# Finishing row 2 in the steps without maxima, and splitting the first scatters around the last row's work

## What was changed

Row 2's chunks are finished in steps 235 to 246 instead of 202 to 217. The choice of experts moves from step 236 to 248, and what follows it by the same 12 steps, so the scatters begin at step 252 instead of 240. Of the 24 scatters 14 stand there as before, 3 stand between the last row's two `scale_heads` and its `normalise_rows`, and 7 behind both `normalise_rows`.

```diff
@@ -55,16 +55,25 @@
 
 INVERT_AT = {(b + 1) * NG * STEPS + 5: b for b in range(B - 1)}
 HEADS_AT = {(b + 1) * NG * STEPS + 8: b for b in range(B - 1)}
-PROJECT_AT = {(c // 2 + 1) * NG * STEPS + (10, 13)[c % 2]: c for c in range(EARLY)}
-TURN2_AT = {(c // 2 + 1) * NG * STEPS + (18, 22)[c % 2]: c for c in range(EARLY)}
-ROUTE_AT = {(c // 2 + 1) * NG * STEPS + (21, 25)[c % 2]: c for c in range(EARLY)}
-CHOOSE_AT = (ALL_UNITS - UNITS - 2 * LEAD) // 2 + 1
+ALONE_AT = (ALL_UNITS - UNITS - 2 * LEAD) // 2
+
+
+def finish_at(in_turn, alone):
+
+    return {alone[c % 2] if c // 2 == B - 2 else (c // 2 + 1) * NG * STEPS + in_turn[c % 2]: c for c in range(EARLY)}
+
+
+PROJECT_AT = finish_at((10, 13), (ALONE_AT, ALONE_AT + 2))
+TURN2_AT = finish_at((18, 22), (ALONE_AT + 6, ALONE_AT + 9))
+ROUTE_AT = finish_at((21, 25), (ALONE_AT + 8, ALONE_AT + 11))
+CHOOSE_AT = ALONE_AT + 13
 COUNT_AT = CHOOSE_AT + 1
 GATE_AT = CHOOSE_AT + 2
 PLACE_AT = COUNT_AT + 2
 SCATTER_AT = PLACE_AT + 1
 TABLE_AT = PLACE_AT + 1
 
+SCATTER_FIRST, SCATTER_NEXT = 14, 17
 S_FIRST, S_MIDDLE = 24, 0
 STREAM = ([("shared", t) for t in range(S_FIRST)]
           + [("routed", j) for j in range(SLOTS[0])]
@@ -692,13 +701,17 @@
                     pool.wait_ge(gated_pool, n_early // TB)
                     pool.wait_ge(zero_rows, 16 * 2 * NG)
                     pool.wait_ge(rows_ready, 1)
-                    for t in PHASES[0]:
+                    for t in range(0, SCATTER_FIRST):
                         scatter(t)
 
             scale_heads(NCH - 2)
             scale_heads(NCH - 1)
+            for t in range(SCATTER_FIRST, SCATTER_NEXT):
+                scatter(t)
             normalise_rows(NCH - 2)
             normalise_rows(NCH - 1)
+            for t in range(SCATTER_NEXT, n_early):
+                scatter(t)
             pool.wait_ge(gate_ready, 2)
             gate_rows(n_early, T)
             pool.wait_ge(gated_pool, n_early // TB + 1)
```

## What the kernel has to compute

```python
x = x + attn(layernorm(x))                      # x: 4 rows x 1024 tokens x 128, 16 heads of 8, softmax
h = layernorm(x).reshape(4096, 128)
gate, expert = top_1(h @ router)                # 8 experts; gate = sigmoid(value)
routed = w2[expert](silu(gate*h @ w1[expert]) * (gate*h @ w3[expert]))
shared = (silu(h @ ws1) * (h @ ws3)) @ ws2
return x + (shared + routed)
```

## Baseline

| | |
|---|---|
| time, median of 3 runs | 871.96 us (871.58 to 876.83) |
| profiled execution, its own time | 873.11 us |
| span of the profile | 871.2 us |
| mean granted TensorE clock | 0.995 |
| PE, DVE, ACT, POOL busy | 95%, 83%, 78%, 21% |
| chain that ended last | PE 45%, DVE 29%, issue 12%, ACT 6%, POOL 5% |

### Profiler output for the unedited kernel

How to read it: one execution, slowest core, us unless ns; L and a number is a source line. 1 busy time by engine, 2 the same in 40 slices (tenths; PEclk the granted TensorE clock), 3 DMA queues, 4 the chain that set the end, 5 groups by cost and what they waited for, 6 DMA issues and landing times.

```text
span 871.2 us, 20759 instructions
## 1 busy us (share of the span) xinstructions
PE 831.9 (95%) x8034; PEld 363.4 (42%) x8034; DVE 725.5 (83%) x935; ACT 681.9 (78%) x1339; POOL 184.5 (21%) x360
## 2 busy tenths in 40 slices
PE   6898999999999999999999999999999999999997
PEld 4433222222222322222332222233223299999997
DVE  6799999999999899999989999999993045555545
ACT  3485999999998899999789999988999932444442
POOL 5165000000014000000310000041006705030175
PEclk9899999999999999999999999999999999999999
DMA  5653930202222030223202021300000120022235
GB/s 148 128 136 99 262 63 5 59 24 42 61 62 59 5 60 5 59 46 72 43 4 43 5 42 23 81 7 5 6 5 27 56 65 2 25 87 65 72 101 149
DMA packets 60401, 50.27 MB, mean 58 GB/s; under 512 B 11952, under 2 KB 49936, under 8 KB 60304
## 3 DMA queue, kind: packets, MB, share of 16 engines
q1 hardware_dynamic: 58088, 44.55, 21.6%
q0 software_dynamic: 2048, 4.20, 1.7%
q10 hardware_dynamic: 168, 0.20, 0.1%
HBM read 29.38 MB, written 19.14 MB: 56 GB/s over the span
## 4 chain that ended last, share of the span: by engine, by line
PE 45%; DVE 29%; issue 12%; ACT 6%; POOL 5%; DMA 2%; SPq 1%; ACTq 0%; POOLq 0%; DVEq 0%
DVE neg_max L1269 25%; PE ps L1023 15%; PE ps L968 12%; PE ps L1148 5%; ACT probs L797 3%; POOL k_aug L710 3%; PE ps L1158 3%; PE ps L1135 3%; PE ps L954 2%; PE ps L901 2%; POOL v_aug L595 1%; ACT o_rows L841 1%; PE ps L1051 1%; PE ps L906 1%; PE ps L1033 1%
## 5 line engine op out<-in xcount | busy, mean ns | idle before, releaser
L1269 DVE TENSOR_REDUCE neg_max<-ps 128x1 f32<-128x1024 f32 x512 | 586.8, 1214 | 16.3 <-PE ps L954 15.3
L797 ACT ACTIVATE probs<-ps 128x512 f32<-128x512 f32 x1024 | 554.1, 597 | 34.9 <-PE ps L968 21.9
L1023 PE MATMUL ps<-probs,v_aug 128*32 128x256 f32 x4096 | 327.0, 391 | 12.4 <-ACT o_rows L841 5.8
L954 PE MATMUL ps<-k_aug,q_aug 48*128 48x512 bf16 x1024 | 306.6, 383 | 5.3 <-DVE neg_max L1269 3.5
L968 PE MATMUL ps<-q_aug,k_aug 51*128 51x512 bf16 x1024 | 306.2, 382 | 1.8 <-DVE max_parts L1291 1.0
L1023 PEld LDWEIGHTS ps<-probs,v_aug 128*32 128x32 f32 x4096 | 81.0, 107 | 221.2 <-issue 118.0
L968 PEld LDWEIGHTS ps<-q_aug,k_aug 51*128 51x128 bf16 x1024 | 61.0, 93 | 205.9 <-ACT probs L797 174.3
L1449 DVE TENSOR_TENSOR probs<-probs,ps 128x384 f32<-128x384 f32 x78 | 43.2, 554 | 95.3 <-ACT probs L855 39.8
L855 ACT ACTIVATE probs<-ps 128x384 f32<-128x384 f32 x78 | 38.2, 491 | 56.3 <-PE ps L1135 39.0
L1148 PE MATMUL ps<-probs,q_aug 128*128 128x128 f32 x552 | 69.4, 276 | 1.2 <-DVE q_aug L1462 1.2
L954 PEld LDWEIGHTS ps<-k_aug,q_aug 48*128 48x128 bf16 x1024 | 57.5, 94 | 26.9 <-DVE neg_max L1269 23.3
(11 more groups left out here) (125 smaller groups left out, 431.2 us busy)
## 6 DMA issues: line engine op xcount, KB each, us to landing
q_parts<-probs SPq DMA_DIRECT2D x24, 128.0 KB, 2.3
k_parts<-probs SPq DMA_DIRECT2D x24, 128.0 KB, 2.4
probs<-x_sorted SPq DMA_DIRECT2D x46, 64.0 KB
y_sorted<-probs SPq DMA_DIRECT2D x46, 64.0 KB
q_aug<-q_parts SPq DMA_DIRECT2D x30, 96.0 KB
k_aug<-k_parts SPq DMA_DIRECT2D x30, 96.0 KB
w<-L_ffn_w_eDF SPq DMA_DIRECT2D x2, 1408.0 KB, 8.1
x_sorted<-zeros SPq DMA_DIRECT2D x7, 384.0 KB, 2.8
```

The costliest lines, as they stand in the source:

```text
L797: act.activation(probs[:, n % 2, head_at(n, p), :], ps[:, ring_bank("scores", n, p), :], ACT.Exp).then_inc(exp_done, 1)
L954: mm = pe.matmul(ps[:, tr_bank(w) + half, :], q_aug[rows, g % NG, pair, t * P:(t + 1) * P], k_aug[rows, g % NG, pair, half * CH:(half + 1) ...
L1023: mm = pe.matmul(ps[32 * j:32 * j + 32, ACC, queries], v_aug[:, g % 2, t, j, :], probs[:, n % 2, j, queries], start=(t == 0 and part == 0) ...
L1269: dve.tensor_reduce(neg_max[:, w // UNITS % 2, u:u + 1], ps[:, tr_bank(w):tr_bank(w) + 2, :], mybir.AxisListType.XY, ALU.max, negate=True) ...
```

## Forecast, written ahead of the run

It took VectorE as the bound where row 2 was finished and ScalarE where its work goes; 871.96 us, minus 2.3 in attention, plus 7.7 of TensorE standing still, gave 877.4 us, 0.6% slower, range 871.0 to 883.0 us.

## Timing with the edit

Slower: a run takes 0.7% more time than it did.

| | before | after |
|---|---|---|
| time, median of 22 runs each | 873.34 us | 879.75 us |
| ratio to before, 95% interval | | 1.007 (1.0053 to 1.0086) |
| span of the profiled execution (its own time) | 871.2 us (873.11 us) | 874.9 us (876.74 us) |
| mean granted TensorE clock | 0.995 | 0.986 |

The change makes the kernel 0.7% slower, about 6.1 us (4.6 to 7.5 us, the interval times 873.34 us).

What follows compares the result with a forecast made beforehand.

Steps and rivals of the forecast that it cites:

- Less work in the steps bound by VectorE: Where row 2 is finished before the change: about 6.3 us of VectorE work and waiting for TensorE goes away.
- a count of maxima in a 50 us window: Between 562 and 612 us: 38 maxima at 1.144 us need 43.5 us; the other 6.5 us are finishing row 2.
- More work in the steps bound by ScalarE: Steps without maxima, where row 2's work goes: 2 us a turned chunk with its logits, 4 us for two.
- The net gain: Attention, with row 2's work moved into steps that ScalarE bounds, should end about 2.3 us earlier.
- The wait at the first routed tile: First routed tile's turn, 746.2 us before: the load needs all 24 scatters, so TensorE stands still for 7.7 us.
- landing and load: Behind the last scatter, issued by 749.5 us: each at most 2.45 us, say 4.4 us together, giving 753.9 us.
- The free scatters: First 14 scatters, ahead of the wait for the inverses, and three between products and roots: they cost nothing.
- nothing given back behind: Behind the stall at the first routed tile: no time returns, since routed tiles run one after another, then the gathers.

## Afterwards

### Why the prediction was right

**The main cause.** The kernel is slower because the last seven of 24 scatters stand on GpSimd behind the last row's second normalisation, and the first routed feed-forward tile may be loaded only when all 24 have landed. TensorE waits 6.20 us there, and its clock falls meanwhile, for 2.0 us more. With the scatters split and row 2 left in its old place, the trace showed these 6.0 + 2.0 us without the gain, 1.3 us more behind them, and a time 12.1 us (9.8 to 14.6) above before; with the seven scatters left out, the wait and the low clock were gone; with four scatters behind the normalisation instead of seven, the wait was 2.34 us and the time 1.7 us (-0.5 to 3.8) above before. The move of row 2 gains, but only 3.19 us.

**Less work in the steps bound by VectorE: right, a little small.** I forecast that 6.3 us would go from there. From the accumulator copy in step 192 (543.29 and 542.12 us) to the end of the last maximum (650.40 and 641.79 us) the traces have 107.11 us before and 99.67 us after, so 7.4 us less. The forecast came from a count of maxima in a 50 us window, and a maximum cut by the window's edge is counted whole: after the change, 45 are counted in 50 us that hold 43.7 at 1.144 us each. That can explain the 1.1 us; no run separates it.

**More work in the steps bound by ScalarE: right in size, by luck in part.** I estimated that these steps give 4 us back, 2 us for each turned chunk with its logits. From the last maximum to the end of attention they take 45.81 us before and 50.06 us after, 4.25 us more. But the chunks and logits cost less than I had put down: 32 exponentials, which take 17.24 us where nothing comes between them, took 19.64 us around both chunks (654.34 to 673.98 us), so 1.2 us a chunk. The rest is a term that I had left out. ScalarE waits three times for score products, 0.94, 0.20 and 0.89 us; the two long waits follow the eight output products of each of row 2's chunks, which hold TensorE for about 1.1 us at 642.86 and at 648.27 us. ScalarE's timeline after the change:

```profile
644.37 3.24 ACT L810 ACTIVATE probs<-ps 128x512 f32<-128x512 f32 x6 [0.94 <-PE ps L981]
647.80 1.08 ACT L810 ACTIVATE probs<-ps 128x512 f32<-128x512 f32 x2 [0.20 <-PE ps L981]
649.78 4.20 ACT L810 ACTIVATE probs<-ps 128x512 f32<-128x512 f32 x8 [0.89 <-PE ps L981]
```

The net gain of 3.19 us, forecast as 2.3 us, was the same to 0.01 us in every trace with row 2 moved. The steps without maxima were not free room: ScalarE needs 4 exponentials a step, 17.24 us for 32 of them, so 2.16 us a step, where two maxima on VectorE need 2.29 us.

**The wait at the first routed tile: right in place and cause, the size off.** I forecast that the turn comes 7.7 us late; counted from the end of attention, it came 6.0 us late. In the forecast the last of the seven scatters ends 8.8 us behind the normalisation and lands, and only then the load starts. The scatters took 8.85 us. The term mis-sized is landing and load, put at 4.4 us behind the last scatter's end. The chain has 2.23 us from the last scatter's start to landing, of which 0.96 us are its own time on GpSimd, and 1.76 us for the load: the turn began 3.1 us behind the scatter's end. The normalisation also ended 0.3 us earlier than before, counted from the end of attention.

The Trainium skill, in DMA: Bandwidth & Descriptors, Anatomy of one DMA, puts a fixed cost of about 2.0 us on a DMA that GpSimd issues, most of it completion. The 2.23 us of the last scatter, 64 KB issued by GpSimd, agree.

**The step that was missing: TensorE's clock.** The prediction let TensorE go on at full speed behind the wait. The granted clock fell to 0.50, and the two groups of products behind the wait cost 2.04 us more than before. With 48 unread transposes ahead of the wait the clock stayed at 1.00, and these 2 us were gone from the trace, though the time, 5.7 us above before, doesn't resolve them. The gain was forecast 0.9 us too small, the wait 1.7 us too long, and the clock was left out at 2.0 us. The last two nearly cancel, and that is luck: without it the sum would not have come so near, +5.4 us forecast, +4.9 us by sections, +6.1 us by the times.

The Trainium skill, in TensorE: Matmul & The Clock Gate, Part 1, says that "the default state is throttled, and activity releases the throttle", with 1.2 and 2.4 GHz as the two levels. The trace agrees: 0.50 behind the wait, 1.00 again after nearly 4 us of products.

**The free scatters, and nothing given back behind: right.** The first 14 ended 7.93 us ahead of the inverses that GpSimd waits for, the next three 3.97 us ahead of the root guess; leaving out the other seven brought the first routed turn to 49.78 us behind attention, against 50.12 us before. From the first routed products to the end it was 122.61 us before and 122.63 us after.

**What stays open.** The times put each changed kernel further above before than its sections do: 6.1 against 4.9 us for the change, 12.1 against 9.4 us for the split alone, and 0.9 us above instead of 3.5 us below with the seven scatters left out (its interval reaches down to -2.1 us). Plain medians lie nearer for the split alone, 10.6 us, and for the scatters left out, 0.9 us below. The profiled execution of the change took 876.74 us, 3.0 us less than the median of its kernel, so its sections describe a quick one. One profiled execution each doesn't show where the differences come from. So the gain of 3.19 us is shown in the traces and not in a time.

### What to carry to other kernels

An engine that looks idle in a stage may still be the one that a chain goes through: ask of each piece put there what waits for its end, and count forward to the first consumer. Here 17 of 24 scatters were free, and each of the other seven cost about 1.3 us. A stage freed of one engine's work is only as roomy as its next bound, here 2.16 against 2.29 us a step. Each of the new waits on TensorE here, of 2.34 to 6.20 us, cost its length and then 1.7 to 2.7 us at the low clock. Splitting work around a consumer isn't free by itself: all 24 scatters together made the last row wait 4.12 us, and the split made the first routed tile wait 6.20 us.

### What the runs showed of the hardware that I had not expected

- TensorE's granted clock fell to 0.50 behind waits of 6.20, 4.12 and 2.34 us alike, and the price didn't follow their length: 2.0 us behind the first, 2.7 us behind the second, and 1.7 us behind the last. Behind the last the clock fell only about 0.9 us after TensorE had gone back to work.
- Work that nobody reads holds the clock: 48 transposes in 5.44 us, then only 0.82 us of idle time, and the granted clock stayed 1.00.
- A load of 64 KB that took 1.8 us elsewhere took 3.6 to 3.7 us three times in one trace and once in another. The three stand in the trace whose last section was 1.3 us longer; the one left its last section at 122.59 us, no longer than before.
